# Word MLP of a byte-token tower: centred rows, the norm factor applied behind the first layer, other first loads

## The diff under test

Positions are no longer stored once per row: a load of 2 rows issued by ACT (`rows`) brings them, and PE spreads them with a product by a 2x128 selector; DVE adds the words to it from PSUM. The rows handed to PE are centred only. Their factor (var + eps)^-1/2 is spread over all partitions by a product with the identity, copied by ACT into SBUF, and DVE multiplies it onto the first layer's product; the norm's bias times the first layer's weights becomes a column (`word_bias`) that gelu adds. The identity matrix is computed by DVE, not loaded. Projection bias and expert biases move from the second load to the last one. The weights' loads wait for the ids, not for the pooled tables. The blocks of zero products have 7, 6 and (after the tower) 10 products in place of 8, 4 and 6. The signals of the routing weights' copies are merged into fewer semaphores (`weights_loaded`), used by the two copies, by PE and by `use_unit`.

```diff
-S_ID, S_TB, S_COL, S_SLOPE, S_SCOL, S_BPROJ, S_B1, S_B2 = 0, 128, 143, 151, 159, 160, 224, 242
-S_DIFF, S_NEGC, S_END = 247, 383, 511
+S_TB, S_COL, S_SLOPE, S_SCOL, S_DIFF, S_NEGC, S_END = 0, 15, 23, 31, 32, 168, 296
+R_POS, R_HALF, R_END = 0, 512, 640
 
...
+L_W2, L_BPROJ, L_B1, L_B2, L_END = 0, 1152, 1216, 1234, 1239
...
-        ident = sm[:, S_ID:S_ID + P]
+        ident = sb("ident", [P, P])[:, :]
         center = cst[:, C_CEN:C_CEN + P]
         tb = sm[:, S_TB:S_TB + B_END]
         slope_bc = sm[:, S_SLOPE:S_SLOPE + H]
         slope_col = sm[0:D, S_SCOL:S_SCOL + 1]
-        bproj_bc = sm[:, S_BPROJ:S_BPROJ + D]
-        b1_sb = sm[:, S_B1:S_B1 + NT1]
-        b2_sb = sm[:, S_B2:S_B2 + 1 + E // 2]
+        late = sb("late", [P, L_END])
+        w2_sb = late[:, L_W2:L_W2 + NT1 * D].rearrange("p (t n) -> p t n", n=D)
+        bproj_bc = late[:, L_BPROJ:L_BPROJ + D]
+        b1_sb = late[:, L_B1:L_B1 + NT1]
+        b2_sb = late[:, L_B2:L_B2 + 1 + E // 2]
...
-        words_sb = sb("words_sb", [P, 5, DT])
+        words_sb = sb("words_sb", [P, 2, DT])
+        rows_sb = sb("rows_sb", [2, R_END])
...
+        factors = top_p[:, :, :].rearrange("p c n -> p (c n)").bitcast(F32)
...
+        def weights_loaded(h, pr):
+
+            if h == 0:
+                return (s("m_copied"), 1) if pr == 2 else (s("m_loaded0"), (1, 2, 0, 3)[pr])
+            return s("m_loaded1"), pr + 1
...
+        def factor_bank(g):
+            return 6 + g
+
+        def word_bank(g):
+            return (7, 2)[g]
...
-            sp.dma_start(words_sb[:, :, :].rearrange("p k n -> p (k n)"), words).then_inc(s("ld_words"), 16)
+            sp.dma_start(words_sb[:, 0, :], words).then_inc(s("ld_words"), 16)
             sp.dma_start(sm[:, :], small).then_inc(s("ld_small"), 16)
             sp.dma_start(tw[:, 0:T_MA], towerw[:, 0:T_MA]).then_inc(s("ld_mlp"), 16)
             sp.dma_start(tw[:, T_MA:T_END], towerw[:, T_MA:T_END]).then_inc(s("ld_tow"), 16)
             sp.dma_start(cst[:, :], consts).then_inc(s("ld_cst"), 16)
             sp.dma_start(ids_sb[:, :, :].rearrange("p c n -> p (c n)"), ids.partition_broadcast(P)
                          ).then_inc(s("ld_ids"), 16)
-            sp.wait_ge(s("pool_mm"), 2)
+            sp.wait_ge(s("ld_ids"), 16)
             sp.dma_start(wa[:, :], attnw).then_inc(s("ld_attn"), 16)
             for k in range(2):
                 sp.dma_start(w1_raw[64 * k:64 * k + 64, :, :].rearrange("p t n -> p (t n)"), w1).then_inc(s("ld_w1"), 16)
-            sp.dma_start(w2_sb[:, :, :].rearrange("p t n -> p (t n)"), w2).then_inc(s("ld_ffn"), 16)
+            sp.dma_start(late[:, :], w2).then_inc(s("ld_ffn"), 16)
...
             pe.wait_ge(s("idle_ready"), 1)
-            keep_warm(6, 8, 512, True)
-
-            pe.wait_ge(s("ld_small"), 16)
-            pe.wait_ge(s("htab_ready"), 2)
-            table_rows_of_words(0)
-            table_rows_of_words(1)
-            keep_warm(6, 4, 512, True)
-
-            for k in range(4):
+            keep_warm(6, 7, 512, True)
+
+            pe.wait_ge(s("ld_rows"), 16)
+            for g in range(2):
+                mm(PS[:, word_bank(g), 0:256], rows_sb[:, R_HALF:R_END], rows_sb[:, 256 * g:256 * g + 256]
+                   ).then_inc(s("pos_mm"), 1)
+            keep_warm(6, 6, 512, True)
+
+            pe.wait_ge(s("ident_ready"), 1)
+
+            def words_transposed(k):
+
                 pe.wait_ge(s("xt_ready"), k + 1)
                 nc.tensor.transpose(PS[:, 4 * (k // 2), k % 2 * P:(k % 2 + 1) * P], xt[:, k, :], ident).then_inc(s("xtT"), 1)
-                if k >= 2:
-                    table_rows_of_words(k)
-
+
+            def word_factors(g):
+
+                pe.wait_ge(s("rstd_t"), g + 1)
+                for k in range(2):
+                    i = mm(PS[:, factor_bank(g), k * P:(k + 1) * P],
+                           rstd["t"][:, 2 * g + k:2 * g + k + 1].broadcast_to([P, P]), ident)
+                i.then_inc(s("factor_mm"), 1)
+
+            def words_first_layer(k, f):
+
+                pe.wait_ge(s("lnT_ready"), k + 1)
+                mm(PS[:, mlp_bank(f, k), 0:256], tw[:, T_L1 + f * P:T_L1 + (f + 1) * P], lnT[:, k * 256:(k + 1) * 256]
+                   ).then_inc(s("mlp1"), 1)
+
+            words_transposed(0)
+            words_transposed(1)
+            table_rows_of_words(0)
             pe.wait_ge(s("ld_mlp"), 16)
-            for k in range(2):
-                pe.wait_ge(s("lnT_ready"), k + 1)
-                for f in range(2):
-                    mm(PS[:, mlp_bank(f, k), 0:256], tw[:, T_L1 + f * P:T_L1 + (f + 1) * P], lnT[:, k * 256:(k + 1) * 256]
-                       ).then_inc(s("mlp1"), 1)
+            for f in range(2):
+                mm(PS[:, factor_bank(0), 256 + f:257 + f], tw[:, T_L1 + f * P:T_L1 + (f + 1) * P], tb[:, B_LB:B_LB + 1])
+            word_factors(0)
+            words_first_layer(0, 0)
+            words_transposed(2)
+            words_transposed(3)
+            words_first_layer(0, 1)
+            word_factors(1)
+            table_rows_of_words(1)
+            words_first_layer(1, 0)
+            words_first_layer(1, 1)
+            table_rows_of_words(2)
+            table_rows_of_words(3)
             for k in range(2):
                 for f in range(2):
                     pe.wait_ge(s("g1_ready"), 2 * k + f + 1)
...
-            keep_warm(6, 6, 512, True)
+            keep_warm(6, 10, 512, True)
...
+            act.dma_start(rows_sb[:, :], rows).then_inc(s("ld_rows"), 16)
...
             a(table_use[:, 1:2], eps_col[:, 0:1], ACT.Gelu)
+
+            def factors_copy(g):
+                act.wait_ge(s("factor_mm"), g + 1)
+                a(factors[:, 256 * g:256 * g + 256], PS[:, factor_bank(g), 0:256], ACT.Copy).then_inc(s("factor_ready"), 1)
+
+            act.wait_ge(s("xtT"), 2)
+            a(lnT[:, 0:256], PS[:, 0, 0:256], ACT.Copy, scale=tb[:, B_LG:B_LG + 1]).then_inc(s("lnT_ready"), 1)
+            factors_copy(0)
+            for f in range(2):
+                a(word_bias[:, f:f + 1], PS[:, factor_bank(0), 256 + f:257 + f], bias=tb[:, B_L1 + f:B_L1 + f + 1]
+                  ).then_inc(s("factor_ready"), 1)
+            act.wait_ge(s("factor_ready"), 3)
             for k in range(2):
                 for f in range(2):
-                    act.wait_ge(s("mlp1"), 2 * k + f + 1)
-                    a(g1[:, f, k * 256:(k + 1) * 256], PS[:, mlp_bank(f, k), 0:256], ACT.Gelu,
-                      bias=tb[:, B_L1 + f:B_L1 + f + 1]).then_inc(s("g1_ready"), 1)
+                    act.wait_ge(s("scaled"), 2 * k + f + 1)
+                    a(g1[:, f, k * 256:(k + 1) * 256], g1[:, f, k * 256:(k + 1) * 256], ACT.Gelu,
+                      bias=word_bias[:, f:f + 1]).then_inc(s("g1_ready"), 1)
+                    if k == 0 and f == 0:
+                        factors_copy(1)
...
+            act.wait_ge(s("ld_ffn"), 16)
...
+                dve.wait_ge(s("pos_mm"), g + 1)
                 tt(htab[:, 2 * g:2 * g + 2, :], words_sb[:, 0:1, :].broadcast_to([P, 2, DT]),
-                   words_sb[:, 1 + 2 * g:3 + 2 * g, :], ALU.add).then_inc(s("htab_ready"), 1)
+                   PS[:, word_bank(g), 0:256].rearrange("p (k n) -> p k n", k=2), ALU.add
+                   ).then_inc(s("htab_ready"), 1)
 
             table_words(0)
             table_words(1)
+            def centred_words(g):
+                ch.settle(marks["t", 2 * g])
+                for k in PAIRS[g]:
+                    v.tensor_scalar(xt[:, k, :], htab[:, k, :], mv["t"][:, k, 0:1], None, ALU.subtract
+                                    ).then_inc(s("xt_ready"), 1)
+
+            def words_gain(k):
+                dve.wait_ge(s("xtT"), 2 * k + 2)
+                dve.wait_ge(s("lnT_ready"), k)
+                v.tensor_scalar(lnT[:, k * 256:(k + 1) * 256], PS[:, 4 * k, 0:256], tb[:, B_LG:B_LG + 1], None, ALU.mult
+                                ).then_inc(s("lnT_ready"), 1)
+
+            def words_scaled(k, f):
+                dve.wait_ge(s("factor_ready"), (1, 4)[k])
+                dve.wait_ge(s("mlp1"), 2 * k + f + 1)
+                cols = slice(k * 256, (k + 1) * 256)
+                tt(g1[:, f, cols], PS[:, mlp_bank(f, k), 0:256], factors[:, cols], ALU.mult).then_inc(s("scaled"), 1)
+
             dve.wait_ge(s("htab_ready"), 1)
             stats_sums("t", table_rows, PAIRS[0])
+            dve.wait_ge(s("ld_small"), 16)
+            v.tensor_scalar(ident, sm[:, S_NEGC:S_NEGC + P], sm[:, S_COL + 4:S_COL + 5], None, ALU.is_equal
+                            ).then_inc(s("ident_ready"), 1)
+            stats_merge("t", PAIRS[0])
+            stats_eps("t", PAIRS[0])
+            centred_words(0)
             dve.wait_ge(s("htab_ready"), 2)
-            stats_sums("t", table_rows, (2,))
-            stats_merge("t", PAIRS[0])
-            stats_sums("t", table_rows, (3,))
-            marks["t", 2] = ch.k
-            stats_eps("t", PAIRS[0])
+            stats_sums("t", table_rows, PAIRS[1])
```

(56 more changed lines are left out.)

## The computation

```python
def _ln(x, g, b):
    mu = jnp.mean(x, axis=-1, keepdims=True)
    var = jnp.mean((x - mu) ** 2, axis=-1, keepdims=True)
    return (x - mu) * jax.lax.rsqrt(var + EPS) * g + b
...
h = emb[chunks] + pos[None, None, :, :]
local = h + _mlp2(_ln(h, lln_g, lln_b), lw1, lb1, lw2, lb2)   # 128 -> 256 -> 128, gelu
summ = local.mean(axis=2) @ pool_w + pool_b
for _ in range(3):                                            # message rounds on chunk states
    ...
    hmsg = _ln(hmsg + upd, mln_g, mln_b)
logits = _ln(local + bc, fln_g, fln_b) @ head_w
...
h = h + attention(_layernorm(h))
h = h + experts(_layernorm(h))
```

## Where the time went without the edit

| what | before |
| --- | --- |
| measured time | 110.5 us median of 3 runs (109.4 to 118.67) |
| the profiled execution's own time | 109.58 us |
| its span on the slowest core | 108.0 us (cores 105.2 to 108.0 us) |
| PE busy | 96.9 us, 90% |
| DVE busy | 75.8 us, 70% |
| ACT busy | 67.1 us, 62% |
| POOL busy | 33.2 us, 31% |
| chain that ended last | PE 60%, DMA 16% (w_raw 11%, sm 5%), issue 7%, DVE 5%, ACT 3%, POOL 3% |
| first loads | words 320 KB in 3.4 us, sm 255.5 KB in 5.2 us, ids 512 KB in 8.8 us, from issue to landing |

### Profiler output for the unedited kernel

One profiled execution on the slowest core, in us unless ns is written; L12 is line 12 of the kernel. 1 busy time (PEld: TensorE's weight loads), 2 busy tenths in 40 slices (PEclk: granted clock), 3 DMA queues, 4 the chain that ended last, 5 costly groups with the idle time before them and its releaser, 6 DMA issues.

```text
span 108.0 us, 3066 instructions; the slowest of 8 cores (105.2 to 108.0 us)
## 1 busy us (share of the span) xinstructions
PE 96.9 (90%) x920; PEld 58.2 (54%) x920; DVE 75.8 (70%) x255; ACT 67.1 (62%) x165; POOL 33.2 (31%) x44
## 2 busy tenths in 40 slices
PE   3949999999977993998999989999999999999970
PEld 1246889888765871445745544564444534354540
DVE  1373706966878989899989789984796785325851
ACT  4059776847876947794347877807568486758500
POOL 6551070002030055374707304430500012724440
PEclk9999999999999999999999999999999999999999
DMA  1998102899400000000000000000000000000011
GB/s 25 239 251 277 41 0 15 262 208 205 154 2 0 6 0 0 3 3 0 6 0 6 3 0 3 0 6 0 0 6 0 0 0 6 6 0 0 0 55 49
DMA packets 1760, 4.96 MB, mean 46 GB/s; under 512 B 208, under 2 KB 848, under 8 KB 1616
## 3 DMA queue, kind: packets, MB, share of 16 engines
q1 hardware_dynamic: 1744, 4.76, 17.1%
HBM read 4.50 MB, written 0.26 MB: 44 GB/s over the span
## 4 chain that ended last, share of the span: by engine, by line
PE 60%; DMA 16%; issue 7%; DVE 5%; ACT 3%; POOL 3%; POOLq 1%; SPq 1%; DVEq 0%; ACTq 0%
PE PS L399 57%; DMA w_raw<-in_w 11%; DMA sm<-in_small 5%; POOL rstd_u L1654 2%; DVE probs L1439 1%; PE PS L751 1%; POOLq L107 1%; POOL yacc L1711 1%; DVE g L1309 1%; ACT square L918 1%; PE PS L427 1%; DVE h_res L1377 1%; DVE ytmp L1549 1%; ACT gring L918 1%; ACT pre L918 1%
## 5 line engine op out<-in xcount | busy, mean ns | idle before, releaser
L918 ACT ACTIVATE gring<-PS,sm 128x512 f32<-128x512 f32 x36 | 23.1, 683 | 9.8 <-PE PS L399 9.8
L399 PE MATMUL PS<-gring,w_sb 128*64 128x512 f32 x72 | 18.7, 598 | 0.0
L399 PE MATMUL PS<-xs,w_hi 128*64 128x512 f16 x72 | 14.2, 384 | 0.3 <-ACT gring L918 0.2
L399 PE MATMUL PS<-xs,w_lo 128*64 128x512 f16 x72 | 14.0, 379 | 0.0
L399 PE MATMUL PS<-idle 128*128 128x512 f16 (+1 forms) x41 | 12.0, 426 | 1.9 <-DVE idle L1188 1.9
L1654 POOL TENSOR_TENSOR rstd_u<-ve_u,minus_half 128x1 f32<-128x1 f32 x4 | 3.0, 758 | 21.1 <-ACT square L918 21.1
L399 PEld LDWEIGHTS PS<-xs,w_hi 128*64 128x64 f16 x72 | 4.6, 108 | 8.1 <-issue 6.8
L1532 DVE COPY mb<-PS 128x512 f32<-128x512 f32 x7 | 4.7, 686 | 5.0 <-PE PS L399 5.0
L1439 DVE TENSOR_TENSOR probs<-PS,decays 128x512 f32<-128x512 f32 x12 | 7.7, 678 | 0.5 <-PE PS L399 0.5
L1701 POOL TENSOR_TENSOR probs<-probs,decays 128x512 f32<-128x512 f32 x4 | 5.2, 1296 | 9.5 <-ACT probs L918 9.5
L399 PEld LDWEIGHTS PS<-idle 128*128 128x128 f16 x41 | 4.2, 112 | 5.8 <-issue 4.3
(11 more groups left out here) (234 smaller groups left out, 235.2 us busy)
## 6 DMA issues: line engine op xcount, KB each, us to landing
w_raw<-in_w SPq DMA_DIRECT2D x2, 576.0 KB, 10.4
tw<-in_towerw SPq DMA_DIRECT2D x1, 608.0 KB, 7.7
w_sb<-in_w SPq DMA_DIRECT2D x1, 576.0 KB, 12.8
ids_sb<-in_ids SPq DMA_DIRECT2D x1, 512.0 KB, 8.8
wa<-in_attnw SPq DMA_DIRECT2D x1, 470.0 KB, 6.0
words_sb<-in_words SPq DMA_DIRECT2D x1, 320.0 KB, 3.4
tw<-in_towerw SPq DMA_DIRECT2D x1, 256.0 KB, 6.2
sm<-in_small SPq DMA_DIRECT2D x1, 255.5 KB, 5.2
```

Of the source, the lines that this page charges most:

```text
L399: return nc.tensor.matmul(o, lhsT, rhs, start=start, stop=stop, skip_group_check=True)
L918: return nc.scalar.activation(o, i, f, **kw)
```

## Expected

Up to the pooled tables the kernel was taken as one serial chain bound by PE's order of work; -0.7 + 2.0 + 0.1 - 0.4, about +1.0 us on 109.6 to 110, gave 110.6 us, range 109.0 to 112.4.

## Timing with the edit

Slower: a run takes 2.3% more time than it did.

The changed kernel takes 112.45 us (median of 4 runs, 112.34 to 112.48). Beside it the kernel before took 110.94 us (median of 109.4, 110.5, 111.37 and 118.67); the ratio is 1.0226, 95% interval 1.0138 to 1.0314: slower, but whether by more than 2% is open. The medians in this text are over all runs, while the ratios leave out runs in a slow state that every kernel shows at times, in which cores of a die are held to a lower clock. The profiled execution took 112.46 us; its span is 110.9 us on the slowest core (108.2 to 110.9 us on the eight), 2.9 us more than before.

The account below looks back on a forecast made before the run.

Parts of the forecast that it names:

- a shift of the pooled tables shifts the end: From the pooled tables the message rounds follow step by step; tables at 14.82 us should begin near 16.
- the transposes start some 0.7 us earlier: Front of PE: without the wait for POOL's power, first two centred tiles near 8.9 us, transposes 0.7 us before 9.59.
- the added products cost 2.0 us, at 0.25 us each: Between transposes and second layer: four factor and two bias products, 1.5 us, plus two table rows, 0.5 us.
- DVE's scaling and ACT's copies add a few tenths behind the last first-layer product: Multiplication on DVE and factor copies on ACT stand in gelu's path and add a few tenths of a us.
- ACT's wait for the expert weights, 0.43 us, goes: Round two: earlier weight loads remove ACT's 0.43 us wait for w_raw, entered in the sum as -0.4 us.
- the smaller loads shorten nothing that PE waits for last: First loads: being smaller, they by themselves shorten nothing PE waits for last; no gain claimed.
- nothing else changes behind the tables: After about 45 us: nothing changes except four more zero products.
- four more zero products fit: PE's idle stretch of 1.39 us after about 45 us takes four more zero products; six took 1.47 us.
- The strongest way to slower: Slow early position products, factor copies holding gelu on ACT: tables past 17.5, 113.0 us; slower by over 2% given 0.12.

## Afterwards

### Why the prediction was wrong, though its direction was right

The main cause has two parts. The change puts more work between the transposes of the word tiles and the second layer, and it puts products of two rows in front of them, behind which PE stays at half its pace on some cores; the time is that of the slowest core. With the two-row products computed over 128 rows (126 of them zeros) the kernel took 110.82 us in place of 112.45; with the norm factor ahead of the first layer again 111.26; with both the positions in the load and the factor in its old place, and the instruction streams aligned as before, 108.59, against 109.68 for the kernel before. A third, smaller part is two gaps of 0.3 to 0.4 us that moved onto the chain. The single effects are not shares of the loss, since they meet on the slowest core, and which core that is differs from run to run.

The forecast was 110.6 us, range 109.0 to 112.4, from a sum of +1.0 us: 0.7 gained before the transposes, 2.1 lost behind them, 0.4 gained on the expert weights. The span of the slowest core grew by 2.9. Of the 1.9 us that are missing, 0.6 lie before the transposes, 0.7 between them and the second layer, 0.6 behind the pooled tables.

- That a shift of the pooled tables shifts the end: right. The tables came 2.69 us later and the span is 2.9 us longer.
- That the transposes start some 0.7 us earlier: wrong on the core that counts. They started at 9.48 us, before at 9.59. The tiles were ready near 9.0 us, as forecast, but six zero products stood ahead of them and took 2.74 us, for PE was at the 1.2 GHz level. Other cores of the kernel before started at 7.2 to 7.9 us already; the sum was made on the slowest core alone, and a view of all cores would have shown that two paces exist. Starting earlier by fewer zero products did not help: with three in place of six the transposes came at 8.94 us on the slow cores, PE was slow for longer behind them, and the kernel took 113.0 us.
- That the added products cost 2.0 us, at 0.25 us each: this is the step that failed most, and in its price. The price was read from products that the core runs at full pace, at 14.8 us. On the three cores with the same late start (9.48 us) where PE was fast soon behind it, the stretch from transposes to second layer took 4.6 to 4.9 us in place of 3.28, so the added work itself cost 1.4 to 1.6, less than forecast. On the slowest core PE stayed at half its pace until about 13 us and the stretch took 6.07 us: 1.2 to 1.4 us of pace, for which the sum had no term.
- That DVE's scaling and ACT's copies add a few tenths behind the last first-layer product: not seen on the slowest core, where PE has no idle time in this stretch. On fast cores it was too small, and for another reason. One `lnT` step moved from DVE to ACT, where it stands behind the decays and a table load: on one core PE idled 0.77 us for it. With the positions spread in the load again and the transposes of one core done by 7.3 us, `lnT` still started at 9.55.
- That ACT's wait for the expert weights, 0.43 us, goes: right on the core that had it. From the chunk state `hT` to the first split of these weights it took 10.38 us before and 9.85 after, of which 0.26 us were lost again by the next norm. Six of the other cores took 9.85 us before too, so there was nothing to win there.
- That the smaller loads shorten nothing that PE waits for last: not borne out. In the kernel before, the two slow cores were those whose small constants landed last, at 6.7 us, and PE had idled 1.46 and 1.39 us for them, ahead of the zero products that held its transposes. What is left of the change without its three costly parts is 1.1 us faster than the kernel before; that the smaller load is the reason was not tested.
- That nothing else changes behind the tables: wrong by 0.7 us. Two gaps without a releaser moved onto the chain, one on ACT (0.34 us), one on DVE (0.41 us). With nothing moved but repeated, fulfilled waits, both left the chain. That kernel took 111.1 us, but ten waits fewer are 0.3 us of work less, its last stretch was 0.4 us longer, and its trace accounts for 0.6 us of the 1.35.
- That four more zero products fit: right; PE still waited 0.91 us for the rows behind them.
- The strongest way to slower that was named, the slow early pace with copies that hold gelu, tables past 17.5 us and 113.0 us, is nearly what came: 17.51 and 112.45. Its first half did it; the copies held nothing on that core. It was given too little weight, 0.12: the sum had no term for a slow pace behind the position products.

The Trainium skill, "TensorE: Matmul & The Clock Gate", section "What's actually happening", says that the throttled state is the default and activity releases it. The traces agree: all eight cores begin at 0.43 us per 512 columns, and all are at half of that later. When it is released differs by core: in the changed kernel four cores were fast before 6.3 us, three from about 10 us, one from about 13 us.

The Trainium skill, "Runtime: NRT & Kernel Launch", section "Instruction fetch mechanics", says that an engine fetches its instructions in blocks and that crossing a boundary is mostly hidden. The gaps here, 0.34 and 0.41 us, moved with the count of instructions and were not hidden; that they are fetches wasn't shown.

### What to carry to other kernels

Look at the early pace of PE on every core before pricing an added product: on a kernel whose time is the slowest core's, a product costs what it costs on the core that is still slow. A product of two rows in a warm-up stretch was not free here; giving it full rows made the kernel 1.6 us faster. Before moving a step to another engine, look at what stands ahead of it in that engine's queue (decays and a table load here), and when an edit adds instructions, look for gaps without a releaser that have moved onto the chain.

### What the runs showed of the hardware that was not expected

- Both levels of PE's clock occur in the same program on different cores: six products of 512 columns took 2.74 us on cores 0, 2, 5 and 6 and 1.47 us on the others, with a mean granted clock printed as 0.997 to 1.000 on all. The printed clock doesn't show this level; the duration of the zero products does.
- With position products of two rows, 4 of 8 cores were slow behind them in each of three profiled executions (the changed kernel, the same with the factor ahead of the first layer, the same with repeated waits moved), and 5 of 8 with three zero products behind them; with 128 rows (one trace), or without position products (two traces), none of 8.
- A gap of 0.3 to 0.4 us without a releaser hangs on the place in an engine's stream: with the same data and semaphores it left the chain when the stream had ten waits less (ACT) or sixteen more (DVE) ahead of it. Such an edit can bring others in: the same stretch of unchanged instructions, from the attention's first products to the end, took 63.2 us in the changed kernel and 63.6 us with the repeated waits moved.
